# The value products of one causal attention: three pieces a turn made two, and the copy of their sums moved behind the fourth exponential

**Profile.** The page is one execution under the profiler, slowest core; times in us unless marked ns, Lnnn a source line. Parts: engine busy times, 40 slices in busy tenths (PEclk is TensorE's granted clock), DMA queues, the critical chain, the costliest instruction groups (busy, mean ns, idle before and its releaser), DMA issues. The chain is left out here.

```text
span 2167.3 us, 30680 instructions
## 1 busy us (share of the span) xinstructions
PE 2032.1 (94%) x9509; PEld 1155.7 (53%) x9510; DVE 1190.4 (55%) x3849; ACT 711.9 (33%) x1202; POOL 419.1 (19%) x611
## 2 busy tenths in 40 slices
PE   7999999899879699999999999995999899999999
PEld 4444444355545356666544444443666577777644
DVE  1446364787757478888601355423333577777432
ACT  1111111254412146666600122210223355555510
POOL 1000000114325212222321122202443100000050
PEclk9999999999989879999999999997999699999999
DMA  7030101112126767887752345379554477777582
GB/s 297 0 121 0 59 21 38 59 48 102 59 90 168 174 97 136 131 137 134 183 219 97 117 151 172 118 238 287 146 145 145 80 129 133 128 135 134 151 278 90
DMA packets 144872, 278.92 MB, mean 129 GB/s; under 512 B 56973, under 2 KB 67349, under 8 KB 131894
## 3 DMA queue, kind: packets, MB, share of 16 engines
q1 hardware_dynamic: 129942, 233.36, 42.6%
q0 software_dynamic: 6560, 21.50, 3.8%
q10 hardware_dynamic: 8272, 22.88, 3.0%
HBM read 188.22 MB, written 85.26 MB: 126 GB/s over the span
## 5 line engine op out<-in xcount | busy, mean ns | idle before, releaser
L2079 DVE CUSTOM_DVE_ANT_0 g_MS<-g_pX,g_MASK 128x256 f32<-128x256 f32 (+3 forms) x512 | 231.1, 489 | 79.5 <-PE g_pX L2138 74.8
L2079 DVE CUSTOM_DVE_ANT_0 d_MS<-d_pX,d_MASK 128x256 f32<-128x256 f32 (+3 forms) x512 | 228.6, 489 | 51.7 <-PE d_pX L2138 43.9
L2027 ACT ACTIVATE g_PT<-g_pS 128x1024 f32<-128x1024 f32 (+1 forms) x192 | 166.0, 882 | 76.3 <-PE g_pS L2154 75.3
L1826 PE MATMUL f_pA<-f_W,f_XT 128*128 128x512 f32 x384 | 175.8, 600 | 5.3 <-PEq L2305 5.3
L2027 ACT ACTIVATE d_PT<-d_pS 128x1024 f32<-128x1024 f32 (+1 forms) x192 | 162.2, 882 | 56.5 <-PE d_pS L2151 56.4
L2138 PE MATMUL d_pX<-d_KS,d_QS 96*128 96x256 f32 (+3 forms) x512 | 158.1, 382 | 16.2 <-DVEq L2071 13.7
L2138 PE MATMUL g_pX<-g_KS,g_QS 96*128 96x256 f32 (+3 forms) x512 | 156.2, 379 | 6.4 <-DVEq L2071 3.7
L2151 PE MATMUL g_pS<-g_QS,g_KS 104*128 104x256 f32 (+3 forms) x512 | 136.2, 345 | 0.5 <-ACT g_PT L2027 0.2
L2138 PEld LDWEIGHTS d_pX<-d_KS,d_QS 96*128 96x128 f32 x512 | 86.2, 199 | 83.4 <-issue 38.4
L2054 POOL TENSOR_SCALAR_AFFINE_SELECT d_PT<-d_PT 128x512 f32<-128x512 f32 x128 | 81.0, 634 | 255.7 <-ACT d_PT L2027 255.7
L2138 PEld LDWEIGHTS g_pX<-g_KS,g_QS 96*128 96x128 f32 x512 | 89.0, 200 | 70.8 <-issue 48.5
(11 more groups left out here) (381 smaller groups left out, 3386.3 us busy)
## 6 DMA issues: line engine op xcount, KB each, us to landing
d_QS<-c_q SPq DMA_DIRECT2D x64, 256.0 KB, 4.4
d_KS<-c_k SPq DMA_DIRECT2D x128, 128.0 KB, 5.7
g_QS<-f_q SPq DMA_DIRECT2D x64, 256.0 KB, 4.4
g_KS<-f_k SPq DMA_DIRECT2D x128, 128.0 KB, 5.6
m_W<-in_w SPq DMA_DIRECT2D x12, 1024.0 KB, 19.3
j_ys<-j_Y SPq DMA_DIRECT2D x48, 256.0 KB, 3.2
f_v<-f_V SPq DMA_DIRECT2D x4, 1088.0 KB, 4.6
g_V<-f_v SPq DMA_DIRECT2D x32, 136.0 KB, 2.1
```

The lines of the kernel that those rows point to most:

```text
L1826: ins = pe.matmul(pA[:, t % 2, m, 0:width], XT[b % 2][:, c, t * P:(t + 1) * P], W[:, c, at:at + width], start=(c == 0), stop=(c == KC - 1))
L2027: act.activation(PT[i % 2][:, heads[0]:heads[-1] + 1, OFF[j]:OFF[j] + N], scores_of(u), ACT.Exp, scale=SCALE).then_inc(exp_ready, 1)
L2079: ins = dve.tensor_tensor_reduce(MS[:, u % (2 * GH), e * N:(e + 1) * N], maxima_of(i * TOPS, u)[:, e], MASK[:, S - N:S], 1.0, -BIG, ALU.ad ...
```

**Starting point.**

| what | value |
|---|---|
| median of three runs (lowest, highest) | 2168.38 us (2165.75, 2168.88) |
| profiled execution: its own time, its span | 2169.09 us, 2167.3 us |
| share of the span busy: PE, DVE, ACT, POOL | 94%, 55%, 33%, 19% |
| layer 3's attention: first and last score matmul | 1712.3 us, 2048.0 us |
| one turn there, from `turn_out` (1799.78 us) to `turn_out` (1810.25 us) | 10.47 us |
| a maxima matmul of 512 columns between two score matmuls, start to next start (1812.71, 1812.99 us) | 0.28 us |
| OV copy on ScalarE in that turn: start, length; the transposes of `turn_out` start | 1808.90 us, 0.60 us; 1810.25 us |
| 1735 to 2015 us: OV copy waits for the value products | 62.6 us in 27 waits |
| 1735 to 2015 us: the weight load of a maxima matmul waits for VectorE | 5.7 us in 27 waits |

**Computes.**

```python
def _L3_attn_ref(x, wq, wk, wv, wo):
    ...
    q, k, v = (proj(wq), proj(wk), proj(wv))
    ...
    scores = jnp.einsum('bnth,bnsh->bnts', q, k) * (1.0 / math.sqrt(h))
    causal = jnp.tril(jnp.ones((T, T), dtype=bool))
    scores = jnp.where(causal, scores, -jnp.inf)
    attn = jax.nn.softmax(scores, axis=-1)
    out = jnp.einsum('bnts,bnsh->bnth', attn, v)
```

**Change tried.** In layer 3's attention (`select` false) the value products of the first key tile come at the head of a turn, ahead of the first score unit, and those of the other three key tiles come together after the fourth score unit. They stood in three places before: behind the second score unit (tile 0), behind the fourth (tile 1), and two maxima units later (tiles 2 and 3). The maxima units are spread again so that one follows each score unit or lies between them. On ScalarE the copy of the value sums comes behind the fourth exponential instead of the third. Layer 2's attention keeps the old order.

```diff
--- before.py
+++ after.py
@@ -2028,7 +2028,7 @@
                                    ACT.Exp, scale=SCALE).then_inc(exp_ready, 1)
                     if u == 2 and more(n, 1):
                         maxima((i + 1) % NBUF, n + 1)
-                    if u == 2 and from_group(n, 1):
+                    if u == (2 if select else 3) and from_group(n, 1):
                         out_rows(n)
                 if following and isinstance(n, int) and n >= NGR - 4:
                     for e in range(2):
@@ -2204,36 +2204,67 @@
                     if ahead:
                         tops(i2, n + 2, units)
 
-                pe.wait_ge(m_loaded[i % 2], 16 * (2 * r + i // 2 + 1))
-                score_unit(i, n, 0)
-                if ahead:
-                    pe.wait_ge(loaded[i2], 16 * NL * (r + (i + 2) // NBUF + 1))
-                    if isinstance(n, int) and n < 2:
-                        pe.wait_ge(ones_set[i2], 2)
-                beside((0,))
-                score_unit(i, n, 1)
-                if behind:
-                    values_of((0,))
-                beside((1,))
-                score_unit(i, n, 2)
-                if more(n, 1):
-                    turn_maxima(n + 1)
-                beside((2,))
-                score_unit(i, n, 3)
-                beside((3,))
-                if behind:
-                    values_of((1,))
-                beside((4, 5))
-                if behind:
-                    values_of((2, 3))
-                beside((6, 7))
-                score_unit(i, n, 4)
-                beside((8,))
-                if behind:
-                    turn_out(n)
-                beside((9,))
-                score_unit(i, n, 5)
-                beside((10,))
+                if select:
+                    pe.wait_ge(m_loaded[i % 2], 16 * (2 * r + i // 2 + 1))
+                    score_unit(i, n, 0)
+                    if ahead:
+                        pe.wait_ge(loaded[i2], 16 * NL * (r + (i + 2) // NBUF + 1))
+                        if isinstance(n, int) and n < 2:
+                            pe.wait_ge(ones_set[i2], 2)
+                    beside((0,))
+                    score_unit(i, n, 1)
+                    if behind:
+                        values_of((0,))
+                    beside((1,))
+                    score_unit(i, n, 2)
+                    if more(n, 1):
+                        turn_maxima(n + 1)
+                    beside((2,))
+                    score_unit(i, n, 3)
+                    beside((3,))
+                    if behind:
+                        values_of((1,))
+                    beside((4, 5))
+                    if behind:
+                        values_of((2, 3))
+                    beside((6, 7))
+                    score_unit(i, n, 4)
+                    beside((8,))
+                    if behind:
+                        turn_out(n)
+                    beside((9,))
+                    score_unit(i, n, 5)
+                    beside((10,))
+                else:
+                    if behind:
+                        values_of((0,))
+                    if ahead:
+                        pe.wait_ge(loaded[i2], 16 * NL * (r + (i + 2) // NBUF + 1))
+                        if isinstance(n, int) and n < 2:
+                            pe.wait_ge(ones_set[i2], 2)
+                    beside((0,))
+                    pe.wait_ge(m_loaded[i % 2], 16 * (2 * r + i // 2 + 1))
+                    score_unit(i, n, 0)
+                    beside((1,))
+                    score_unit(i, n, 1)
+                    beside((2,))
+                    if more(n, 1):
+                        turn_maxima(n + 1)
+                    beside((3,))
+                    score_unit(i, n, 2)
+                    beside((4,))
+                    score_unit(i, n, 3)
+                    beside((5,))
+                    if behind:
+                        values_of((1, 2, 3))
+                    beside((6, 7))
+                    score_unit(i, n, 4)
+                    beside((8,))
+                    if behind:
+                        turn_out(n)
+                    beside((9,))
+                    score_unit(i, n, 5)
+                    beside((10,))
 
             for g in range(2):
                 pe.wait_ge(ones_set[g], 2)
```

**Forecast.** TensorE was taken to bound layer 3's attention; 0.22 us saved a turn in 29 turns gave 6.4 us, with a little taken off for ScalarE, so the forecast was 2162.2 us, range 2158.0 to 2167.5.

**Effect.** The kernel needs nearly the same time, 0.49% less.

| | before | after |
|---|---|---|
| median of seven runs each (lowest, highest) | 2165.75 us (2160.07, 2169.38) | 2153.28 us (2148.58, 2165.68) |
| ratio after / before, 95% interval | | 0.9951, 0.9930 to 0.9971 |
| profiled execution: its own time, its span | 2169.09, 2167.3 us | 2156.16, 2154.4 us |
| one full turn, output transposes to output transposes, of layer 3's attention (mean of 28) | 10.48 us | 10.17 us |
| its first score matmul to its first output transposes | 24.56 us (1712.28 to 1736.84) | 18.27 us (1713.86 to 1732.13) |

The change makes the kernel faster by 0.49%, or 10.6 us of 2165.75; the interval goes from 6.3 to 15.2 us.

The account below looks back on a forecast made before the run.

Parts of the forecast that it names:

- the sum: Layer 3's attention: 0.22 us a turn in the 29 turns with both value products and maxima, giving 6.4 us.
- TensorE bounds the stage: Layer 3's attention: TensorE busy for all 52 us of a 52 us stretch at full granted clock, VectorE 40.27, ScalarE 30.35.
- One switch to the value products fewer saves 0.22 us a turn: Turns 1 to 29: joining tiles 1 to 3 saves 0.14 us, one entry fewer another 0.09 or so; taken as 0.22.
- the 0.14 and 0.09 us: Value products: 0.14 us from joining tiles 1 to 3, about 0.09 from the maxima matmul entering a piece (0.37 against 0.28).
- a little gain: After tiles 2 and 3: the small wait of about 0.2 us for VectorE should go, which may add a little.
- The new order leaves the waits for VectorE near zero: Turn laid out by the read durations: each maxima unit comes just as its bank is free.
- ScalarE is the tight place: After the third exponential: MR copy, DMA issue, fourth exponential, 0.60 us OV copy, ending about when output transposes want it.
- The fear that the output transposes would wait: ScalarE's chain ends about 0.4 us late; 29 turns lose 0.2 us net, 2174 us; chance of over 0.2% slower 0.11.

**Why the prediction was half right: the direction and the joining held, the size did not.**

The measured ratio 0.9951 is a gain of 10.6 us (6.3 to 15.2). The prediction had 6.4 us, taken down a little to 6.2 for ScalarE, from the first median of 2168.38 us; that gave 2162.2 us with a range down to 2158.0, and the median is 2153.28 us, 8.9 us below the forecast. About 2.6 us of that distance is the kernel before itself, whose median over more runs was 2165.75 us. The rest is gain that was not in the sum.

**The main cause.** The kernel is faster because TensorE, which is busy throughout layer 3's attention, needs 10.17 us a turn instead of 10.48 us (8.7 us in 28 intervals), and, for a smaller part that the times fix only loosely, because with the new order of turn 0, the first and only turn without value products, its granted clock stays at 2.4 GHz where it used to be at 1.2 GHz for some 10 us (5.7 us in the traces, waits included). Less 0.7 us lost in the last turns, that is the 13.8 us by which the attention shrank in the two profiled executions.

**"TensorE bounds the stage"** held. It is busy for 52 of 52 us at full clock before and after.

**"One switch to the value products fewer saves 0.22 us a turn"** held in kind, and the term was small for the turn as a whole, which shrank by 0.31 us; over 28 intervals that is 8.7 us where the prediction had 6.4 in 29 turns. The joined products and the one entry fewer gave the 0.14 and 0.09 us that the prediction had read for them. The other 0.08 us came from the two maxima units behind the products, 0.46 us instead of 0.54: their weight load had waited 0.2 us a turn for VectorE (5.7 us in 27 waits) and no longer does. The prediction named that wait, as "a little gain", and left it out of the sum. With tiles 1 and 2 to 3 taken apart again and nothing else changed the turn went from 10.17 to 10.43 us, so a separate piece costs 0.26 us. The Trainium skill says in TensorEngine Tiling (Array Packing), Key Properties, that changing the tiling mode, and not merely the tile, drains TensorE. By that rule the cost is paid per piece and not per matmul, and the trace agrees: three tiles joined take 1.42 us, and two pieces of the same number of columns, one with 8 matmul records and one with 16, take 0.77 us each.

**"The new order leaves the waits for VectorE near zero"** held, but the prediction took it as a condition and priced it at nothing. It carries at least as much as the joining. Joining the three tiles in the old order made the turn 10.99 us and the kernel 14 us slower (ratio 1.0064, 1.0043 to 1.0086): tile 1's products had been standing where TensorE now waits 0.73 us a turn for VectorE. With the maxima units spread as well, but tile 0 still behind the second score unit, the turn was 10.48 us, the same as before the change; opening the turn with tile 0 brought it to 10.17 us. So, step by step, joining alone costs 0.51 us, spreading the maxima units gives back 0.51 and the opening gives 0.31. The gains do not add: opening and spreading without the joining give 0.05 us (10.43). Joining and opening without the spreading was not run. The 0.98 us of products at the head give VectorE time for the last maxima units of the turn before, the normalising and the split.

**The step that failed** is the sum, which counted 29 full turns and nothing else ("It applies in the 29 turns that have both value products and maxima"). It missed in two terms: the full turn gains 0.31 us and not 0.22, as above, and the change also reorders turn 0, which has no value products and which the prediction put at nothing without looking at it. In the trace of before the clock reached full speed at about 1718 us, TensorE then waited 0.39 and 0.17 us for VectorE, and the clock fell to half until about 1731.7 us. With only turn 0 in the new order the stretch from the first score matmul to the first output transposes fell from 24.56 to 18.86 us, the clock did not fall, and the kernel was 3.9 us faster (ratio 0.9982, 0.9967 to 0.9997). With only turn 0 in the old order it was 24.56 us again. Over eight traces the three kernels with the old turn 0 take 24.6 to 24.7 us there, the five with the new one 18.0 to 18.9 (some 0.5 us of the difference is a maxima unit that the new order puts ahead of that first score matmul). The Trainium skill describes in TensorE: Matmul & The Clock Gate, HAM oscillation, a kernel whose waits for DMA, longer than the stretches of matmuls between them, put TensorE's clock back to half each time. The trace of before shows a fall where the waits ahead of it were of only 0.39 and 0.17 us, so it is not that case.

**How much of the time that clock is worth stays open.** The traces say 5.7 us, waits included. The times say less: 3.9 us (0.7 to 7.1) for the new turn 0 alone, and the changed kernel with the old turn 0 had a ratio of 0.9954 against 0.9951, which can't be told apart. The mean granted clock of each run gives its time at half clock, twice the span times what the clock lacks of 1: over the 59 runs listed with their clock that have the old turn 0 (43 of them of the kernel before) it averages 175.5 us, over the 44 with the new one 171.2 us. The difference of 4.3 us (0.7 to 7.9, an estimate) is less than the 10.2 us by which the clock was down in the trace of before, and at half speed it is worth about 2.2 us. So the executions that were not traced seem to lose less, or not every time. Span times mean clock takes the clock out of the time, and it averages 2067.3 us for the changed kernel, 2068.2 with the old turn 0, 2076.1 with the new turn 0 alone and 2075.8 before, each to about 2 us: by this estimate the turns gain some 8 us whatever turn 0 does, and what turn 0 gains comes through the clock. That waits in turn 0 are what pulls the clock down was not tried by itself; only the order of turn 0 was.

**"ScalarE is the tight place"** did not hold. ScalarE finished the copy of the sums 0.32 us before the output transposes started (1803.12 and 1803.44 us), and with the copy back behind the third exponential the turn was 10.17 us as well and the ratio the same, 0.9951. The fear that the output transposes would wait came true only once, by 0.25 us, in the first turn without maxima units (the transposes behind the last turn wait in both kernels):

```profile
2026.18 0.66 PE L2188 MATMUL g_pM<-g_ident,g_OV 128*128 128x128 f32 x4 [0.25 <-ACT g_OV L2019]
...
2030.51 0.44 PE L2151 MATMUL g_pS<-g_QS,g_KS 104*128 104x384 f32 x1 [0.49 <-ACT g_PT L2027]
```

(PE timeline of after.) The last three intervals got 0.66 us longer together, a small loss that the prediction left out.

**What to carry to other kernels.**

Work that can stand anywhere in TensorE's order is worth most where TensorE would otherwise wait for another engine: before joining two pieces to save a switch, see what wait the gap was covering. Here the same joining was worth 0.26 us a turn in one order and cost 0.51 us in the other. And read the first turns of a loop by themselves, with the clock beside them; a prologue without its filler work waits in places where the steady turns do not, and in the trace here the half clock behind it, with those waits, cost 5.7 us, as much as some eighteen turns save.

**What the runs showed of the hardware that was not expected.**

- TensorE's clock, at full speed for about 3 us, fell back to 1.2 GHz behind waits for VectorE of 0.39 and 0.17 us, with TensorE busy for 3.61 and 3.79 of the 4 us in the windows around it, and then stayed there for some 10 us of unbroken work. With one wait of 0.31 us in the same place (3.69 of 4 us busy) it stayed up.
- With the old turn 0 left in the changed kernel the clock did not rise at all for the first 18 us behind the first score matmul, though TensorE was busy for 3.51 to 4.00 of each 4 us, and that stretch took the same 24.56 us as in the kernel before, where the clock rose early and fell again. Turn 1 has another order in the two kernels, so the equal lengths may be chance.
- A piece of products on 32-column tiles, split off between full-width matmuls, costs 0.26 us. Pieces of 8 and of 16 matmul records with the same number of columns both took 0.77 us.
